# Masked attention: probabilities are summed on ScalarE and scaled on GpSimd before the turn, in place of a product with ones

**Trace summary.** One profiled execution on the slowest core, in us unless ns is written; L12 is line 12 of the kernel. 1 busy time (PEld: TensorE's weight loads), 2 busy tenths in 40 slices (PEclk: granted clock), 3 DMA queues, 4 the chain that ended last, 5 costly groups with the idle time before them and its releaser, 6 DMA issues. The chain is left out here.

```text
span 3185.5 us, 88343 instructions
## 1 busy us (share of the span) xinstructions
PE 3017.8 (95%) x34369; PEld 2466.6 (77%) x34369; DVE 2186.4 (69%) x5188; ACT 2009.2 (63%) x3697; POOL 941.1 (30%) x812
## 2 busy tenths in 40 slices
PE   8999999979999999999979999999999999799999
PEld 7888888857877877877868888788788787564798
DVE  5777777766666666666644788778778877567543
ACT  5777777757767767677743677676666766332444
POOL 3444444337656555555630000000000000111210
PEclk9999999989999999999989999999999999899899
DMA  2111111237888888888885111111111110552000
GB/s 86 47 46 46 46 46 46 57 52 128 151 141 150 151 137 146 152 145 148 156 188 173 35 42 49 55 42 49 56 42 42 54 36 19 179 163 77 7 21 27
DMA packets 643036, 273.37 MB, mean 86 GB/s; under 512 B 549387, under 2 KB 617952, under 8 KB 642736
## 3 DMA queue, kind: packets, MB, share of 16 engines
q1 hardware_dynamic: 613168, 225.13, 33.6%
q10 hardware_dynamic: 29568, 44.05, 4.2%
HBM read 113.37 MB, written 21.50 MB: 42 GB/s over the span
## 5 line engine op out<-in xcount | busy, mean ns | idle before, releaser
L1310 POOL TENSOR_TENSOR front_parts<-wide_prob,front_parts 128x1024 f16<-128x1024 f32 x256 | 549.1, 2146 | 377.5 <-ACT front_parts L1536 318.6
L1629 DVE TENSOR_REDUCE wide_row_max<-wide_score 128x1 f32<-128x1024 f32 x256 | 312.6, 1221 | 167.4 <-PE wide_score L1348 166.5
L1348 PE MATMUL wide_score<-wide_kT,wide_qT 128*128 128x512 f32 x1536 | 414.3, 405 | 4.9 <-ACT wide_prob L1524 3.3
L1524 ACT ACTIVATE wide_prob<-wide_score,wide_neg_max 128x1024 f32<-128x1024 f32 x256 | 285.2, 1114 | 157.3 <-DVE wide_neg_max L1632 151.0
L886 ACT ACTIVATE mask_prob<-mask_prob,mask_row_min 128x256 f32<-128x256 f32 x512 | 232.0, 503 | 161.7 <-DVE mask_row_min L966 161.7
L1348 PEld LDWEIGHTS wide_score<-wide_kT,wide_qT 128*128 128x128 f32 x1536 | 277.5, 190 | 66.0 <-issue 8.9
L1536 ACT ACTIVATE front_parts<-wide_prob 128x1024 f16<-128x1024 f32 x256 | 269.8, 1054 | 16.8 <-ACT wide_prob L1524 8.3
L2472 DVE TENSOR_REDUCE cell_row_max<-cell_score 128x8 f32<-128x512 f32 x192 | 131.0, 682 | 148.5 <-PE cell_score L2097 146.6
L117 POOL TENSOR_TENSOR cell_var_eps<-cell_mean_var,const_eps 128x4 f32<-128x4 f32 x8 | 1.6, 202 | 651.9 <-DVE cell_mean_var L111 651.9
L1364 PE MATMUL wide_turn<-front_probT,wide_v 128*128 128x256 f16 x1536 | 189.5, 273 | 2.5 <-DMA front_probT<-front_parts 2.5
L1364 PE MATMUL wide_pv<-front_probT,wide_v 128*128 128x256 f16 x1536 | 189.9, 273 | 0.5 <-DMA front_probT<-front_parts 0.5
(11 more groups left out here) (364 smaller groups left out, 6845.6 us busy)
## 6 DMA issues: line engine op xcount, KB each, us to landing
cell_w_stage<-cell_weights ACTq DMA_DIRECT2D x24, 768.0 KB, 6.1
mask_ctx<-in_ctx SPq DMA_DIRECT2D x32, 512.0 KB, 3.9
ctx_ctx<-in_ctx SPq DMA_DIRECT2D x32, 512.0 KB, 4.2
mask_mask<-in_mask_BxS_ik SPq DMA_DIRECT2D x32, 256.0 KB, 4.0
front_probT<-front_parts SPq DMA_TRANSPOSE x512, 3.2
cell_w_stage<-in_L_ffn_We ACTq DMA_DIRECT2D x24, 256.0 KB, 2.7
cell_w_stage<-in_L_ffn_Wo ACTq DMA_DIRECT2D x24, 256.0 KB, 3.1
front_x_all<-in_x SPq DMA_DIRECT2D x32, 128.0 KB, 2.0
```

The source lines that it names most:

```text
L1310: pool.tensor_tensor(parts[:, s % 2, LO, :], prob[:, s % 2, :], parts[:, s % 2, HI, :], ALU.subtract).then_inc(part_lo, 1)
L1348: mm = pe.matmul(score[:, s % 2, half * 512:(half + 1) * 512], qT[:, u_par, a, s * P:(s + 1) * P], kT[:, par, b, half * 512:(half + 1) * 5 ...
L1524: act.activation(prob[:, s % 2, :], score[:, s % 2, :], ACT.Exp, bias=neg_max[:, s % 2:s % 2 + 1], scale=SHARP, accum_out=row_sum[:, u_par ...
L1629: dve.tensor_reduce(row_max[:, one], score[:, s % 2, :], AX.X, ALU.max).then_inc(max_found, 1)
```

**Old kernel.**

| what | value |
|---|---|
| median of 3 runs | 3191.99 us (3191.54 to 3194.13) |
| profiled execution, its own time | 3187.25 us |
| its span | 3185.5 us |
| TensorE matmul busy over the span | 3017.8 us (95%) |
| VectorE | 2186.4 us (69%) |
| ScalarE | 2009.2 us (63%) |
| GpSimd | 941.1 us (30%) |
| mean granted TensorE clock | 0.981 |

**Computes.**

```python
def _L0_xattn_ref(query, keys, values, mask, Wq, bq, Wk, bk, Wv, bv, Wo, bo):
    ...
    energy = jnp.einsum('bhqd,bhkd->bhqk', q, k)
    energy = jnp.where(mask[:, None, None, :] == 0, jnp.float32(-1e+20), energy)
    attention = jax.nn.softmax(energy / np.sqrt(HEAD_DIM), axis=-1)
    out = jnp.einsum('bhqk,bhkd->bhqd', attention, v)
    out = out.transpose(0, 2, 1, 3).reshape(N, Lq, EMBED)
    return out @ Wo.T + bo
...
x = x + _L0_xattn_ref(_layernorm(x, axis=-1), ctx_1024, ctx_1024, mask_BxS2_ik0, ...)
```

**Change tried.** The exponential on ScalarE also adds up each row (`accum_out`). VectorE inverts the two sums of a step (eight small reciprocals in a unit in place of one large one), and GpSimd multiplies the step's probabilities, 128 x 512, by them before TensorE turns them. The matmuls with ones are dropped, VectorE picks the output alone out of PSUM, into one of two buffers of its own, and TensorE's projection waits for the pick. GpSimd's scalings stand between the halves of the mask, the layer norm of unit u+2, the spreading of q and the bias; VectorE's reciprocals stand at fixed places in its order, and the layer norm's statistics move forward.

```diff
--- before.py
+++ after.py
@@ -462,11 +462,11 @@
     v = mem.sb("v", [P, 2, 2 * KT, D])
     prob = mem.sb("prob", [P, 2, PAIRS, CTX])
     row_min = mem.sb("row_min", [P, 2, PAIRS])
-    ones = mem.sb("ones", [P, ROWS])
+    row_sum = mem.sb("row_sum", [P, 2, PAIRS])
+    inv_sum = mem.sb("inv_sum", [P, 2, PAIRS])
     probT = mem.sb("probT", [P, PER_BATCH, 2, KT, P])
     parity = mem.sb("parity", [P, 2])
-    o_sb = mem.sb("o", [P, 2, DH, 2, S])
-    oT = mem.sb("oT", [P, DH, P])
+    oT = mem.sb("oT", [P, 2, DH, P])
...
@@ -593,17 +591,18 @@
             pool.wait_ge(centred, u + 1)
             pool.tensor_tensor(xn[:, :], xn[:, :], rstd[:, :].to_broadcast([P, D]), ALU.mult).then_inc(xn_ready, 1)
 
-        def read_mask(u, k):
-
-            pool.wait_ge(mask_loaded[k], loads(u, k))
-            if later(u):
-                pool.wait_ge(min_found, (u - 1) * STEPS)
-            pool.tensor_tensor(pool_cell[:, 2 + k:3 + k], mhalf[:, 0:1], mhalf[:, 0:1], ALU.add)
-            for b in range(2):
-                ins = pool.tensor_scalar(shut[:, k, b].rearrange("p t r -> p r t"),
-                                         mask_sb[:, k, b * CTX:(b + 1) * CTX].rearrange("p (r t) -> p r t", t=KT), 0.0, SHUT,
-                                         ALU.is_equal, ALU.mult)
-            ins.then_inc(shut_ready, 1)
+        def read_mask(u, k, b):
+
+            if b == 0:
+                pool.wait_ge(mask_loaded[k], loads(u, k))
+                if later(u):
+                    pool.wait_ge(min_found, (u - 1) * STEPS)
+                pool.tensor_tensor(pool_cell[:, 2 + k:3 + k], mhalf[:, 0:1], mhalf[:, 0:1], ALU.add)
+            ins = pool.tensor_scalar(shut[:, k, b].rearrange("p t r -> p r t"),
+                                     mask_sb[:, k, b * CTX:(b + 1) * CTX].rearrange("p (r t) -> p r t", t=KT), 0.0, SHUT,
+                                     ALU.is_equal, ALU.mult)
+            if b == 1:
+                ins.then_inc(shut_ready, 1)
 
         def spread(u, k):
 
@@ -613,13 +612,12 @@
                                    qT[:, part].bitcast(F32).rearrange("p h b q -> p (h b) q").unsqueeze(2).to_broadcast([P, 2 * DH, 2, S]),
                                    parity[:, :].unsqueeze(1).unsqueeze(3).to_broadcast([P, 2 * DH, 2, S]), ALU.mult).then_inc(q_spread, 1)
 
-        def scale_o(u):
-
-            pool.wait_ge(inv_ready, u + 1)
-            if positive(u):
-                pool.wait_ge(y_mm, u + 1)
-            pool.tensor_tensor(oT[:, :, :], o_sb[:, VALUE].rearrange("p h b q -> p h (b q)"),
-                               o_sb[:, SUM].rearrange("p h b q -> p h (b q)"), ALU.mult).then_inc(o_scaled, 1)
+        def scale_probs(u, t):
+            b, s = t // PER_BATCH, t % PER_BATCH
+            pool.wait_ge(inv_ready, u * STEPS + t + 1)
+            two = slice(s * 2, s * 2 + 2)
+            pool.tensor_tensor(prob[:, b, two, :], prob[:, b, two, :], inv_sum[:, b, two].unsqueeze(2).to_broadcast([P, 2, CTX]), ALU.mult)\
+                .then_inc(prob_scaled, 1)
 
         def add_bias(u, k):
 
@@ -627,21 +625,31 @@
             pool.tensor_tensor(x_of(u), x_of(u), out_bias[:, :], ALU.add).then_inc(bias_added, 1)
 
         def body(u, k, first, last):
+            scale_probs(u, 1)
             if not last:
-                read_mask(u + 1, 1 - k)
-            if not first:
-                scale_o(u - 1)
+                read_mask(u + 1, 1 - k, 0)
+            scale_probs(u, 2)
+            if not last:
+                read_mask(u + 1, 1 - k, 1)
+            scale_probs(u, 3)
+            if not last and has_second(u):
+                inverse_std(u + 2)
+                normalise(u + 2, k)
+            scale_probs(u, 4)
             if not last:
                 spread(u + 1, 1 - k)
-                if has_second(u):
-                    inverse_std(u + 2)
-                    normalise(u + 2, k)
+            scale_probs(u, 5)
+            scale_probs(u, 6)
             add_bias(u, k)
-
-        pool.wait_ge(pool_set, 4)
+            scale_probs(u, 7)
+            if not last:
+                scale_probs(u + 1, 0)
+
+        pool.wait_ge(pool_set, 3)
         inverse_std(0)
         normalise(0, 0)
-        read_mask(0, 0)
+        for b in range(2):
+            read_mask(0, 0, b)
         pool.wait_ge(prep_step, 1)
         spread(0, 0)
 
@@ -649,8 +657,8 @@
         inverse_std(1)
         normalise(1, 1)
         pool.wait_ge(prep_step, 3)
+        scale_probs(0, 0)
         units(pool, body)
-        scale_o(UNITS - 1)
 
     @block.tensor
     def _(pe):
@@ -716,11 +724,11 @@
                                        w_kv[:, 1, part_w, ih, :], start=(i == 0 and ih == 0), stop=(i == 2 and ih == DH - 1))
             mm.then_inc(v_ready, 1)
 
-        def project_o(u):
-
-            pe.wait_ge(o_scaled, u + 1)
+        def project_o(u, k):
+
+            pe.wait_ge(o_picked, (u + 1) * 4)
             for ih in range(DH):
-                mm = pe.matmul(ring[0][:, 0:D], oT[:, ih, :], wT[:, O, ih, :], start=(ih == 0), stop=(ih == DH - 1))
+                mm = pe.matmul(ring[0][:, 0:D], oT[:, k, ih, :], wT[:, O, ih, :], start=(ih == 0), stop=(ih == DH - 1))
             mm.then_inc(y_mm, 1)
 
         def scores(u, k, b):
@@ -743,7 +751,7 @@
         def turn_probs(u, t):
             g = u * STEPS + t
             b, s = t // PER_BATCH, t % PER_BATCH
-            pe.wait_ge(exp_done, g + 1)
+            pe.wait_ge(prob_scaled, g + 1)
             if t > 0 or positive(u):
 
                 pe.wait_ge(turn_copied, g)
@@ -761,14 +769,11 @@
             if hf == 0 and (b == 1 or positive(u)):
 
                 pe.wait_ge(o_picked, u * 4 + b * 2)
-            for what in (VALUE, SUM):
-                at = (what * DH + hf) * P
-                for kt in range(KT):
-                    for r in range(ROW):
-                        p = hf * ROW + r
-                        lhs = v[:, k, b * KT + kt, p * ROWS:(p + 1) * ROWS] if what == VALUE else ones[:, :]
-                        mm = pe.matmul(heads[r * ROWS:(r + 1) * ROWS, at:at + P], lhs,
-                                       probT[:, p // 2, p % 2, kt, :], start=(kt == 0), stop=(kt == KT - 1))
+            for kt in range(KT):
+                for r in range(ROW):
+                    p = hf * ROW + r
+                    mm = pe.matmul(heads[r * ROWS:(r + 1) * ROWS, hf * P:(hf + 1) * P], v[:, k, b * KT + kt, p * ROWS:(p + 1) * ROWS],
+                                   probT[:, p // 2, p % 2, kt, :], start=(kt == 0), stop=(kt == KT - 1))
             mm.then_inc(heads_ready, 1)
 
         def body(u, k, first, last):
@@ -802,7 +807,7 @@
             if not first:
                 if not last:
                     pe.wait_ge(k_copied, nxt * 2 + 1)
-                project_o(u - 1)
+                project_o(u - 1, 1 - k)
 
             turn_probs(u, 6)
             attend(u, k, 2)
...
@@ -883,7 +888,8 @@
             act.wait_ge(min_found, u * STEPS + t + 1)
             for i in range(2):
                 p = s * 2 + i
-                ins = act.activation(prob[:, b, p, :], prob[:, b, p, :], ACT.Exp, bias=row_min[:, b, p:p + 1], scale=-1.0)
+                ins = act.activation(prob[:, b, p, :], prob[:, b, p, :], ACT.Exp, bias=row_min[:, b, p:p + 1], scale=-1.0,
+                                     accum_out=row_sum[:, b, p:p + 1])
             ins.then_inc(exp_done, 1)
 
         def copy_turned(u, t):
@@ -997,28 +1003,24 @@
             dve.wait_ge(ctx_hi, v_ * DH + h + 1)
             low(ctxT[:, LO, h, :], ring[h][:, :], ctxT[:, HI, h, :]).then_inc(in_copied, 1)
 
-        def pick(u, b):
+        def pick(u, k, b):
 
             dve.wait_ge(heads_ready, u * GROUPS + (b + 1) * DH)
-            if b == 0 and positive(u):
-
-                dve.wait_ge(o_scaled, u)
-            src = heads[:, :].rearrange("p (w h o q) -> p w h o q", w=2, o=2, q=S)
-            for what in (VALUE, SUM):
-                ins = dve.tensor_scalar(o_sb[:, what, :, b, :], src[:, what, :, 0, :], parity[:, 0:1], None, ALU.mult)
-            ins.then_inc(o_picked, 1)
+            if b == 0 and later(u):
+
+                dve.wait_ge(y_mm, u)
+            src = heads[:, 0:DH * P].rearrange("p (w o q) -> p w o q", o=2, q=S)
+            dst = oT[:, k, :, b * S:(b + 1) * S]
+            dve.tensor_scalar(dst, src[:, :, 0, :], parity[:, 0:1], None, ALU.mult).then_inc(o_picked, 1)
 
             dve.wait_ge(o_picked, u * 4 + b * 2 + 1)
-            for what in (VALUE, SUM):
-                ins = dve.scalar_tensor_tensor(o_sb[:, what, :, b, :], src[:, what, :, 1, :], parity[:, 1:2], o_sb[:, what, :, b, :],
-                                               ALU.mult, ALU.add)
-            ins.then_inc(o_picked, 1)
-
-        def invert(u):
-
-            dve.wait_ge(o_picked, (u + 1) * 4)
-            sums = o_sb[:, SUM].rearrange("p h b q -> p (h b q)")
-            dve.reciprocal(sums, sums).then_inc(inv_ready, 1)
```

(48 more changed lines are left out.)

**After the run.** The edit cost 3.5% of the run time.

The changed kernel takes 3302.57 us (median of 4 runs, 3297.72 to 3314.2) against 3192.62 us before (3191.54 to 3194.13): ratio 1.0351, 95% interval 1.0335 to 1.0367, or about 110 us in 32 units. The profiled execution, the longest of the four, has a span of 3312.5 us, 127 us more than the one before. Of these, 119 us lie in the masked stage: the next stage starts on TensorE at 774.32 us, against 655.03 us before. The stages behind it have the same code, and in the eight traces of this document they take 2530 to 2541 us.

What follows compares the result with a forecast made beforehand. TensorE was taken to bound the masked stage before; after the change, waits of some 7.2 us against 2.5 us saved make a unit about 24.2 us. 4.7 x 32 = 150 us more gives 3342 us, range 3265 to 3415.

Steps and rivals of the forecast that it cites:

- The main cause, that turns wait for their scalings: Masked stage: every TensorE turn now waits for exponential, reciprocal and scaling; waits of some 7.2 us a unit.
- The delays of turns 4 and 6: VectorE's reciprocals of steps 4 and 6, behind q's and k's low parts: turn 4 about 3 us later, then 1 us more.
- the mask halves cost about 1.3 us, the first exponentials about 2 us, and these waits follow one another: GpSimd's mask halves between scalings 1 to 3, and the next unit's first exponentials, add 1.3 and 2 us in sequence.
- The four terms: Waits around a unit: turn 4 about 3 us, step 6 1, mask halves 1.3, first exponentials 2; given as some 7.2.
- TensorE sets the time: Masked stage of the kernel before: TensorE, busy 98.65 of 100 us, bounds the unit of 19.48 us.
- the 2.5 us it was to save: Dropping the products with ones, 12.7 us in 100, takes about 2.5 us of TensorE off each unit.
- The path I named as the strongest to the other side: Scalings run far enough ahead, no turn waits, TensorE stays full: 32 x 2.5 us off, 3113 us; chance of faster 0.08.
- The reads on ScalarE: Sixteen accumulator reads a unit add 16 x 0.195 = 3.1 us to ScalarE, bringing it to some 17.2 us.
- 7.2 - 2.5 = 4.7: Forecast lengthening of a masked-stage unit: 7.2 us of waits less 2.5 us saved on TensorE; 4.7 x 32 = 150 us.

**Why the direction was right, and which terms were not.**

The forecast was slower by 150 us (3342 us); it is slower by 110 us (3302.57 us).

**The main cause, that turns wait for their scalings, held.** The kernel became slower because TensorE's turns (its transposes of the probabilities, one for each of the eight steps of a unit) wait for probabilities that GpSimd scales late. With the scalings still running but no turn waiting for them the kernel took 3163.64 us, 139 us less than the changed one and 29 us less than the one before. Of the 139 us, 80 hang on the place of two short reciprocals in VectorE's order: moved ahead of the low parts of q and k (what VectorE computes as the rest of q and k beside ScalarE's copies), with all work kept, they brought the time to 3222.95 us. In the changed kernel step 4's sums are ready at 316.70 us, but VectorE first waits for ScalarE's copy of q, and the reciprocal of 0.15 us starts at 319.39 us.

**The delays of turns 4 and 6 held.** I forecast some 3 us and 1 us more, from reciprocals behind the low parts of q and k. From the second scores to turn 4 a unit at full clock went from 4.66 to 7.44 us (+2.78), from turn 5 to turn 6 from 1.52 to 2.58 us (+1.06).

**The step "the mask halves cost about 1.3 us, the first exponentials about 2 us, and these waits follow one another" failed.** Turn 3 does wait 1.11 us for its scaling, but that lies inside the stretch that ends with turn 4 and is counted there already: turn 3 ends at 316.71 us, when ScalarE ends step 4's exponentials as well (316.70 us). With the mask halves and the layer norm moved out of the way besides the two reciprocals, the kernel took 3231.52 us, not less than 3222.95. The stretch with the first exponentials, from the next first scores to the end of the next second scores, went from 8.52 to 8.43 us, and in it no matmul waits for a scaling. So the 3.3 us of these two terms did not lengthen the unit. (The four terms as written add up to 7.3 us, not 7.2.)

**The step "TensorE sets the time", and the 2.5 us it was to save, failed too.** With the product left out of the kernel before, and nothing else changed, the time stayed at 3194.87 us against 3192.92 us. TensorE was nearly full, but a ring of waits of the same length ran beside it. Its course is read from the waits left in that run: through VectorE's large reciprocal and the context's low parts, ScalarE's exponentials, q, k and TensorE's next scores. That the reciprocal lies on it is shown: without it as well the time fell to 3162.53 us, so product and reciprocal together were worth about 29 us. The term itself was too large besides: TensorE's busy time in a unit fell from 19.20 to 17.57 us without the product, 1.6 us and not 2.5, as the lengths that I added up overlap. In the changed kernel the three other stretches of a unit (turn 4 to 5, turn 6 to the next first scores, and from there to the end of the next second scores) shrank by 0.20 + 0.46 + 0.09 = 0.75 us. The path I named as the strongest to the other side, 3113 us with TensorE full, was therefore not open: even with no wait for the scalings the time was 3163.64 us. The Trainium skill, in "Perfetto Trace Analysis", section "Identifying the Most-Contended Engine", says that the busy share of matmuls is not a good measure of how near a kernel is to its limit, because pipelined instructions look smaller in a trace. This case agrees that the share misleads: at 98.65% busy, no time was gained when it fell to 91.28%.

**The reads on ScalarE: half of what I added.** I added 16 x 0.195 us to its busy time and got 17.2 us a unit; it is 15.63 us. A read takes 190 ns, but it overlaps the exponential that follows it. Without any reads the kernel took 3281.78 us, 21 us less; of these 12 us are the shorter unit, and the rest can be the clock.

The sum comes out as +2.78 + 1.06 - 0.75 = 3.09 us in a unit at full clock, 99 us in 32, where I had 7.2 - 2.5 = 4.7. Waits that did not add up and a saving that was mostly not there made up for one another in part, and the clock, which I had left out, added some more: that the size came out as near as it did is partly luck. In 15 units of the profiled execution, at a lower granted clock, another 1.2 us come on top, some 18 us. Together this is 117 us, where the masked stage of that execution lasts 119 us longer.

**What stays open.** Between the kernel with the two reciprocals early (3222.95 us) and that without the wait (3163.64 us) 59 us remain. Moving the reciprocal of step 3, the mask halves and the layer norm as well only moved the wait from turn 4 to turn 5, behind ScalarE's copy of q and GpSimd's spread. That the length of exponential, read, reciprocal and scaling is what is left is argued from that trace and not shown by a run of its own. Open as well is what holds the unit at 18.7 us when no turn waits for a scaling; TensorE is busy 93.05 of 100 us there.

**What to carry to other kernels.**

Before a product is removed from the busiest engine, leave it out alone and look: 98.65% busy did not make it the limit here, as a ring of waits over VectorE, ScalarE and TensorE was just as long. Do not take the sum of the pieces' lengths for what they cost: pieces of 2.5 us in a unit freed 1.6 us. A short instruction put into an engine's fixed order takes on every wait ahead of it, so ask for each one what the engine will be waiting for when the input is ready. And waits that lie side by side do not add up: cut the unit at a few events and compare the stretches rather than sum the delays.

**What the runs showed of the hardware that was not expected.**

The granted clock of TensorE fell inside some units of the changed kernel, as read from its trace. Windows of TensorE alone around one such place (length, busy, granted clock, DMA), and the timeline of the same:

```profile
367.10:368.30 1.20, 1.09 (x20) 1.00 0.00 0
368.30:371.10 2.80, 2.80 (x15) 0.51 0.00 0
```

```profile
367.20 0.66 PE L760 MATMUL mask_turn<-const_ident,mask_prob 128*128 128x128 f32 x4 [1.72 <-POOL mask_prob L619]
367.79 0.64 PE L775 MATMUL mask_heads<-mask_probT,mask_v 128*32 128x128 f32 x16
368.37 2.93 PE L710 MATMUL mask_ring<-mask_ctxT,mask_w_kv 128*128 128x512 f32 x6
```

After turn 4's wait of 1.72 us, the third in this unit after 0.47 and 1.12 us, the six matmuls of k's second projection run at 0.51, which is the level of 1.2 GHz, and take 2.93 us against 1.66 us at full clock. As k's copy and the next turns wait for them, the unit takes 23.89 us instead of 22.61. Units with the same waits do not all show it, and what decides was not settled. The Trainium skill, in "TensorE: Matmul & The Clock Gate", section "What's actually happening", says that a gate passes half or all of the clock's pulses according to how busy the array has been of late; the 0.51 agrees with the half. With the reciprocals of steps 4 and 6 moved ahead of the low parts the granted clock stayed at 1.00 from 200 to 600 us, so some of the 80 us that this gave can be clock: 2.13 x 32 = 68 us are stretches of the unit at full clock, and the rest fits the units at the lower clock.

A read of the accumulator takes 190 ns on ScalarE but adds less: two exponentials take 0.91 us together before, and 1.08 us with their two reads (302.35 to 303.43 us in the changed kernel).
